# A graph network's dense passes: VectorE's residual step moved to the head of the last pass's round, and the result stores of all dense passes issued from ScalarE's queue

## The chip, the cores and the metric

One core of a Trainium2 chip runs the whole program in one launch. The time is device microseconds (us) of one execution; the time of the kernel before is the median of three runs. One further execution was recorded by the hardware profiler, and every trace number below comes from it.

## What is computed

Four graph layers follow one another on 50000 nodes of 128 features, with 12500 edges. Each layer ends in a residual sum and a normalization over the features. Cut to what matters:

```python
edge_index = jnp.stack([src, dst])
x = layernorm(x + L0(x, ...))   # edge network with softplus, segment sum, node network, batch norm
x = layernorm(x + L1(x, ...))   # concat(x, mean of neighbours) @ W.T + b
x = layernorm(x + L2(x, ...))   # relu(x @ W_self.T + b + mean of relation messages)
x = layernorm(x + L3(x, ...))   # below
# L3, the node part:
h    = relu(xc @ W1[:d] + xn @ W1[d:] + b1)
mask = sigmoid(h @ W2 + b2)
agg  = segment_sum(mask / (segment_sum(mask)[row] + 1e-09) * xn, row)
emb  = where(deg > 0, 0.5 * x + 0.5 * agg, x)
out  = relu(emb @ Wl + bl)
```

## The kernel before

Each layer is an edge stage (`edges0`, `edges12`, `edges3`: gather the rows of the edges' ends, form messages, scatter-add them into a table in device memory) and a dense pass over all nodes (`dense0` to `dense3`). Stages are separated by a barrier of all engines. Only the dense passes are changed.

A dense pass walks over U = 49 units of 1024 nodes: 128 partitions with K = 8 rows of 128 features each, so one unit is a 128x1024 float32 tile of 512 KB. Every engine runs its own in-order program, written out by hand as a software pipeline: in round t an engine works on unit t for one step, on unit t-1 for the next, and so on, and waits on semaphores for what the others give it. A DMA is issued from an engine's queue in that engine's program order, so a wait in front of it holds whatever that engine issues behind it. All loads and all stores of the dense passes are issued by SyncE (SP).

- `dense0` has two loops. The first (lines 571 to 599 on SP's side, PE L617 and L626, ScalarE L657 and L660, VectorE L699 and L707) loads `tb`, turns it on TensorE, takes exp and log on ScalarE, forms `hb` on VectorE (L699) and stores it to `hidden` (SP L593), while TensorE and VectorE collect statistics for the batch norm. The second loads `xt` (L582) and `hs` (L584, from `hidden`), forms the product into one of four PSUM pairs (PE L640, L642, L645), squares it (ScalarE L671), sums (VectorE L732), takes the root (ScalarE L676, L681), scales into `xo` (VectorE L739) and stores it (SP L603). Here SP's round u is: load of unit u+3, which waits for the product of unit u-1 (`y_mm`), then the wait for `y_done` of unit u and its store.
- `dense1` loads `xs` (L1094) and `tb` (L1097), turns `xs` on TensorE, multiplies; GpSimd (POOL) scales the table part (L1119), VectorE adds (L1184), and the class `Norm` normalizes: `act_square` (L1016), `dve_sum` (L1023), `act_root` (L1029, L1034), `dve_scale` (L1040). Store: SP L1101.
- `dense2` is the same with a relu and a second residual sum `y` (L1316) and a second turning and centring product on TensorE. Store: SP L1218.
- `dense3`: POOL forms `kept` (L1385) and `part` (L1387) in one go; VectorE adds them to `emb` (L1471); TensorE turns `emb`, multiplies it by `wl` into the single PSUM pair `zp`; VectorE forms `y` = relu(zp) + xs (L1479); TensorE turns `y` and multiplies by `centring` into `yp`; then `Norm`. Store: SP L1366.

In `dense3` the round t of each engine has this order. TensorE: turn `emb` (t-2), product `z` (t-3), turn `y` (t-5), product `yp` (t-6). ScalarE: copy `ef` (t-2), root (t-7), copy `yf` (t-5), square (t-6). VectorE: `has` and `deg` (t), sum (t-7), `keep` and `inv` (t), `emb` (t-1), `y` (t-4), scale (t-7). POOL: `kept`, `part` (t). `z` needs `y` of the unit before it, since both use the one pair `zp`.

Buffers: `hb`, `xo`, `xt`, `hs` and `dense0`'s `tb` have four slots, `tb` five elsewhere, `xs` five, seven and eight in the three later passes.

Of the kernel before, what the change touches and what calls it, by code (L numbers as in the profile page):

```python
# [5 lines left out]
ALU = mybir.AluOpType  # L6
# [23 lines left out]
def rows_of(u):  # L30
    return P if u < U - 1 else LAST
# [513 lines left out]
def dense0(nc, m, a):  # L545

    with ExitStack() as ctx:  # L547
# [24 lines left out]
        @block.sync  # L572
        def _(sp):
            def load(u):
                if u >= 4:
                    sp.wait_ge(*z_mm.at(u - 3))
                sp.dma_start(tb[u % 4][0:rows_of(u), :, :], unit_rows(m.table[0], u)).then_inc(*tb_in.up(u))

            def load_x(u):
                if u >= 4:  # L580
                    sp.wait_ge(*y_mm.at(u - 3))
                sp.dma_start(flat(xt[u % 4][:, :, :]), a["xt"][u]).then_inc(*xt_in.up(u))  # L582
                n = 4 * rows_of(u)
                sp.dma_start(hs[u % 4][:, :, 0:n], m.hidden[u].rearrange("p (h n) -> p h n", h=2)[:, :, 0:n]  # L584
                             ).then_inc(*hs_in.up(u))
            for u in range(3):
                load(u)
            for u in range(U):
                if u + 3 < U:
                    load(u + 3)  # L590
                n = 4 * rows_of(u)
                sp.wait_ge(*z_done.at(u + 1))
                sp.dma_start(m.hidden[u].rearrange("p (h n) -> p h n", h=2)[:, :, 0:n], hb[u % 4][:, :, 0:n]  # L593
                             ).then_inc(*hb_out.up(u))
            for i in range(4):
                sp.wait_ge(*hb_out.at(max(u for u in range(U) if u % 4 == i)))
            for u in range(3):
                load_x(u)
            for u in range(U):
                if u + 3 < U:  # L600
                    load_x(u + 3)
                sp.wait_ge(*y_done.at(u + 1))
                sp.dma_start(unit_rows(m.x[1], u), xo[u % 4][0:rows_of(u), :, :]).then_inc(*xo_out.up(u))  # L603
            for i in range(4):
                sp.wait_ge(*xo_out.at(max(u for u in range(U) if u % 4 == i)))

# [42 lines left out]
        @block.scalar  # L649
        def _(act):  # L650
            nc.scalar.preload_act_table_set(TABLES)
            for t in range(U):
                n = 4 * rows_of(t)
                act.wait_ge(*z_mm.at(t + 1))
# [3 lines left out]
                                     ACT.Exp).then_inc(*z_exp.up())  # L658
                act.wait_ge(*z_exp.at(t + 1))
                nc.scalar.activation(soft[t % 3][:, :, 0:n], soft[t % 3][:, :, 0:n], ACT.Ln, bias=1.0).then_inc(*z_ln.up())  # L660
            act.wait_ge(*var_done.at(1))
            nc.scalar.activation(c["log"], c["var"], ACT.Ln, bias=m.eps[:, :]).then_inc(*log_done.up())
            act.wait_ge(*log_done.at(1))
            nc.scalar.activation(c["rstd"], c["log"], ACT.Exp, scale=-0.5).then_inc(*std_done.up())
            for t in range(U + 2):
# [6 lines left out]
                if t >= 1 and t - 1 < U:  # L672
# [6 lines left out]
                    if u >= 2:  # L679
                        act.wait_ge(*y_done.at(u - 1))  # L680
                    nc.scalar.activation(rs[u % 2][0:n, :], lg[u % 2][0:n, :], ACT.Exp, scale=-0.5).then_inc(*y_std.up())  # L681

        @block.vector
        def _(dve):
# [359 lines left out]
def wide(ap):  # L1044
    return ap.rearrange("p (r n) -> p r n", r=K)
# [26 lines left out]
def dense1(nc, m, a):  # L1072

    with ExitStack() as ctx:
# [14 lines left out]
        def _(sp):  # L1089
            def load(u):  # L1090
# [4 lines left out]
                if u >= 5:  # L1095
                    sp.wait_ge(*part_done.at(u - 4))
                sp.dma_start(tb[u % 5][0:n, :, :], unit_rows(m.table[1], u)).then_inc(*tb_in.up(u))  # L1097

            def store(u):
                sp.wait_ge(*nm.done.at(u + 1))  # L1100
                sp.dma_start(unit_rows(m.x[2], u), xo[u % 4][0:rows_of(u), :, :]).then_inc(*xo_out.up(u))  # L1101
            for u in range(4):
                load(u)
            for t in range(U + 4):
                if t + 4 < U:
                    load(t + 4)
                if t >= 4:
                    store(t - 4)
            for i in range(4):
                sp.wait_ge(*xo_out.at(max(u for u in range(U) if u % 4 == i)))  # L1110

# [26 lines left out]
        @block.scalar  # L1138
        def _(act):
            nc.scalar.preload_act_table_set(TABLES)  # L1140
            for t in range(U + 3):
                if t < U:
                    n = rows_of(t)
                    act.wait_ge(*turned.at(t + 1))
# [6 lines left out]
                    nm.act_square(act, u, flat(y[u % 5][0:rows_of(u), :, :]))  # L1151
                if 0 <= t - 3 < U:
                    nm.act_root(act, t - 3, m.eps)

        @block.vector
        def _(dve):
# [31 lines left out]
def dense2(nc, m, a):  # L1188

    with ExitStack() as ctx:  # L1190
# [15 lines left out]
        def _(sp):  # L1206
            def load(u):
# [4 lines left out]
                if u >= 5:  # L1212
                    sp.wait_ge(*part_done.at(u - 4))
                sp.dma_start(tb[u % 5][0:n, :, :], unit_rows(m.table[2], u)).then_inc(*tb_in.up(u))

            def store(u):
                sp.wait_ge(*nm.done.at(u + 1))
                sp.dma_start(unit_rows(m.x[3], u), xo[u % 4][0:rows_of(u), :, :]).then_inc(*xo_out.up(u))  # L1218
            for u in range(4):
                load(u)  # L1220
            for t in range(U + 5):
                if t + 4 < U:
                    load(t + 4)
                if t >= 5:
                    store(t - 5)
            for i in range(4):
                sp.wait_ge(*xo_out.at(max(u for u in range(U) if u % 4 == i)))

# [41 lines left out]
        @block.scalar  # L1270
        def _(act):
            nc.scalar.preload_act_table_set(TABLES)
            for t in range(U + 6):
                if t < U:
                    n = rows_of(t)
# [13 lines left out]
                if 0 <= t - 4 < U:  # L1289
                    u = t - 4  # L1290
                    act.wait_ge(*y_mm.at(u + 1))
                    nm.act_square(act, u, yp[u % 2][0:rows_of(u), :])

        @block.vector
        def _(dve):
# [39 lines left out]
def dense3(nc, m, a, out):  # L1335

    with ExitStack() as ctx:
# [16 lines left out]
        def _(sp):  # L1354
            def load(u):
# [4 lines left out]
                if u >= 5:  # L1360
                    sp.wait_ge(*part_done.at(u - 4))
                sp.dma_start(tb[u % 5][0:n, :, :], unit_rows(m.table[3], u)).then_inc(*tb_in.up(u))

            def store(u):
                sp.wait_ge(*nm.done.at(u + 1))
                sp.dma_start(unit_rows(out, u), xo[u % 4][0:rows_of(u), :, :]).then_inc(*xo_out.up(u))  # L1366
            for u in range(4):
                load(u)
            for t in range(U + 7):
                if t + 4 < U:  # L1370
                    load(t + 4)
                if t >= 7:
                    store(t - 7)
            for i in range(4):
                sp.wait_ge(*xo_out.at(max(u for u in range(U) if u % 4 == i)))

# [45 lines left out]
        @block.scalar  # L1422
        def _(act):
            nc.scalar.preload_act_table_set(TABLES)
            for t in range(2, U + 8):
                if 0 <= t - 2 < U:
                    u = t - 2
# [14 lines left out]
                if 0 <= t - 6 < U:  # L1442
                    u = t - 6
                    act.wait_ge(*y_mm.at(u + 1))
                    nm.act_square(act, u, yp[u % 2][0:rows_of(u), :])

        @block.vector
        def _(dve):
            for t in range(U + 8):
                if t < U:  # L1450
                    n = rows_of(t)
                    dve.wait_ge(*tb_in.at(t))
# [12 lines left out]
                if 0 <= t - 1 < U:  # L1465
# [3 lines left out]
                    if u >= 2:  # L1469
                        dve.wait_ge(*e_turned.at(u - 1))  # L1470
                    nc.vector.tensor_tensor(emb[u % 2][0:n, :, :], part[u % 2][0:n, :, :], kept[u % 2][0:n, :, :], ALU.add  # L1471
                                            ).then_inc(*emb_done.up())
                if 0 <= t - 4 < U:
                    u = t - 4
                    n = rows_of(u)
                    dve.wait_ge(*z_mm.at(u + 1))
                    if u >= 2:
                        dve.wait_ge(*y_turned.at(u - 1))  # L1478
                    nc.vector.scalar_tensor_tensor(y[u % 2][0:n, :, :], wide(zp[0:n, :]), 0.0, xs[u % 8][0:n, :, :],  # L1479
                                                   ALU.max, ALU.add).then_inc(*y_part.up())  # L1480
                if 0 <= t - 7 < U:
                    u = t - 7
                    n = rows_of(u)
# [96 lines left out]
```

## Time and profile before

| what | value |
|---|---|
| median of 3 runs | 3309.36 us (3302.26 to 3316.78) |
| the profiled execution | 3314.87 us |
| its span, first to last instruction | 3312.8 us |
| TensorE / TensorE weight load busy | 2110.8 / 1883.5 us |
| VectorE / ScalarE / GpSimd busy | 1485.1 / 842.0 / 1702.5 us |
| mean granted TensorE clock | 0.82 of full speed |
| DMA | 599.92 MB, mean 181 GB/s |

The five loops of the dense passes lie, by the first and last instruction that touch their tiles, in about these stretches of the span: `dense0` first loop 571 to 722 us, second loop 722 to 992, `dense1` 1350 to 1568, `dense2` 1947 to 2248, `dense3` 2709 to 3303. Busy shares over the whole span mix stages with different limits; each loop has to be read by itself. In the rows of a timeline, a bracket such as [0.89 <-DVE d_y L1184] says how long the engine was idle before the instruction and what ended that. PEclk is the TensorE clock that was granted, 1.00 being 2.4 GHz and 0.50 being 1.2 GHz.

### The profile page before, as it was taken

How to read it: one execution, taken by the hardware profiler on the slowest of the kernel's cores; microseconds unless marked ns; L12 is line 12 of the kernel's file. 1: busy time of each engine (PE TensorE's matmuls, PEld its weight loads, DVE VectorE, ACT ScalarE, POOL GpSimd, SP SyncE). 2: the span in 40 equal slices, each digit the busy share in tenths (PEclk: the TensorE clock that was granted, in tenths of full speed). 3: DMA queues.
4: the chain of work that ended last, by engine and by line, in shares of the span. 5: the costliest groups of instructions: out<-in, count | busy, mean ns of one | idle time of the engine just before them, and what ended most of it. 6: DMA issues, size and time to landing. Idle time of an engine off the chain costs nothing. (4 is left out here: it accounts for less than half of the span.)

```text
span 3312.8 us, 37920 instructions
## 1 busy us (share of the span) xinstructions
PE 2110.8 (64%) x14181; PEld 1883.5 (57%) x14181; DVE 1485.1 (45%) x2454; ACT 842.0 (25%) x1388; POOL 1702.5 (51%) x1188
## 2 busy tenths in 40 slices
PE   3991433978873445675677769994445436666665
PEld 3880322547773445575577769993434326666665
DVE  4550111864441121598455538882111125555554
ACT  0120111742220000464000025652111112222222
POOL 4644886000005778565577744445777764333331
PEclk9995766989996666898899989997677667777777
DMA  5999433968875653797566558753333344444431
GB/s 168 353 328 354 68 56 54 379 266 304 309 263 190 154 152 62 283 388 273 163 167 172 129 166 281 276 205 80 61 61 58 55 126 135 135 135 135 135 107 56
DMA packets 224308, 599.92 MB, mean 181 GB/s; under 512 B 33412, under 2 KB 88020, under 8 KB 215680
## 3 DMA queue, kind: packets, MB, share of 16 engines
q1 hardware_dynamic: 148992, 532.84, 44.7%
q0 software_dynamic: 75136, 64.66, 13.3%
q8 instruction: 115, 1.88, 0.2%
q14 instruction: 65, 0.53, 0.0%
HBM read 337.29 MB, written 260.09 MB: 180 GB/s over the span
## 5 line engine op out<-in xcount | busy, mean ns | idle before, releaser
L319 POOL DMA_INDIRECT table<-e_sums,all_lidx_src x294 | 467.2, 1589 | 176.7 <-issue 83.5
L290 PE MATMUL pair<-e_msg,e_same 128*128 128x132 f32 (+2 forms) x1944 | 316.1, 332 | 44.1 <-issue 39.1
L290 PEld LDWEIGHTS pair<-e_msg,e_same 128*128 128x128 f32 (+1 forms) x1944 | 305.1, 244 | 60.7 <-issue 58.1
L789 POOL DMA_INDIRECT e_gx<-x,all_ids_dst x98 | 96.6, 986 | 469.9 <-POOLq L547 440.3
L1023 DVE TENSOR_REDUCE d_ss<-d_sq 128x8 f32<-128x1024 f32 (+1 forms) x147 | 178.6, 1215 | 317.8 <-ACT d_sq L1016 317.8
L1385 POOL TENSOR_TENSOR d_kept<-d_xs,d_keep 128x1024 f32<-128x1024 f32 (+1 forms) x49 | 134.8, 2752 | 325.1 <-DVE d_inv L1464 325.1
L257 DVE SCALAR_TENSOR_TENSOR e_same<-e_krow,all_key_src,all_mask 128x128 f32<-128x128 f32 (+4 forms) x294 | 142.2, 542 | 177.4 <-PE pair L290 99.1
L1236 POOL TENSOR_TENSOR d_part<-d_tb,d_inv 128x1024 f32<-128x1024 f32 (+1 forms) x49 | 133.8, 2732 | 153.5 <-DVE d_inv L1309 153.5
L1067 PEld LDWEIGHTS pair<-all_w_self,d_xf 128*128 128x128 f32 (+1 forms) x1568 | 207.0, 192 | 7.2
L1067 PE MATMUL pair<-all_w_self,d_xf 128*128 128x128 f32 (+1 forms) x1568 | 207.7, 276 | 0.0
L302 ACT COPY e_sums<-pair 128x264 f32<-128x264 f32 (+1 forms) x196 | 64.6, 380 | 535.8 <-PE pair L290 517.9
L810 PE MATMUL pair<-all_wrel,e_masked 128*128 128x128 f32 x1568 | 190.1, 284 | 13.6 <-DVE e_masked L868 13.5
L319 POOL DMA_INDIRECT table<-e_sums,all_lidx_dst x98 | 160.3, 1636 | 71.7 <-ACT e_sums L302 46.9
L810 PEld LDWEIGHTS pair<-all_wrel,e_masked 128*128 128x128 f32 x1568 | 186.3, 200 | 17.9 <-DVE e_masked L868 17.5
L819 PE MATMUL pair<-all_ident,e_gx 128*128 128x128 f32 x196 | 43.4, 360 | 238.4 <-DMA e_gx<-x,all_ids_dst 161.0
L1067 PE MATMUL pair<-all_centring,d_yf 128*128 128x128 f32 (+1 forms) x1568 | 191.3, 275 | 2.5 <-DVE d_xo L1040 2.5
L923 PE MATMUL pair<-all_ident,e_gx 128*128 128x128 f32 x196 | 53.0, 422 | 207.4 <-DMA e_gx<-x,all_ids_src 116.3
L1067 PEld LDWEIGHTS pair<-all_centring,d_yf 128*128 128x128 f32 (+1 forms) x1568 | 182.6, 191 | 3.0 <-ACT d_yf L1441 1.4
L1067 PEld LDWEIGHTS pair<-all_wl,d_ef 128*128 128x128 f32 (+1 forms) x784 | 172.7, 303 | 11.4
L1119 POOL TENSOR_TENSOR d_part<-d_tb,d_inv 128x1024 f32<-128x1024 f32 (+1 forms) x49 | 132.2, 2697 | 83.4 <-DVE d_inv L1170 83.4
L1065 PE MATMUL pair<-all_blrows,all_ones 128*128 128x512 bf16 (+1 forms) x98 | 58.2, 594 | 183.1 <-DVE d_y L1479 183.1
L857 DVE COPY e_msg<-pair 128x512 f32<-128x512 f32 (+2 forms) x52 | 34.1, 660 | 306.9 <-PE pair L807 156.3
(192 smaller groups left out, 4810.0 us busy)
## 6 DMA issues: line engine op xcount, KB each, us to landing
table<-all_zero SPq DMA_DIRECT2D x66, 1188.0 KB
d_tb<-table SPq DMA_DIRECT2D x144, 528.0 KB, 5.7
x<-d_xo SPq DMA_DIRECT2D x144, 512.0 KB, 3.7
d_xs<-x SPq DMA_DIRECT2D x144, 512.0 KB, 5.1
e_xt<-in_xt SPq DMA_DIRECT2D x49, 512.0 KB, 7.5
d_xt<-in_xt SPq DMA_DIRECT2D x49, 512.0 KB, 5.4
table<-e_z SPq DMA_DIRECT2D x48, 512.0 KB, 5.2
d_tb<-table SPq DMA_DIRECT2D x48, 512.0 KB, 5.7
```

What stands on the lines that cost most here:

```text
L257: last = nc.vector.scalar_tensor_tensor(self.same[g % 2][0:n, i, 0:w], self.krow[g % 3][0:n, 0:w], self.key[0:n, c:c + 1], m.mask[0:n, (3 ...
L290: last = nc.tensor.matmul(m.bank[j // 2][0:n, (j % 2) * w:(j % 2) * w + w], self.same[g % 2][0:sizes[i], i, j * P:j * P + n], self.msg[g % ...
L302: last = self.nc.scalar.copy(self.sums[g % self.depth][:, 2 * i:2 * i + 2, 0:w], self.m.bank[i][:, 0:2 * w].rearrange("p (c n) -> p c n", ...
L319: pool.indirect_dma_start(out=self.table[:, :], out_offset=index(self.lidx[0:n, c:c + 1]), in_=self.sums[g % self.depth][0:n, j, :], in_of ...
L789: pool.indirect_dma_start(out=gx[g % 4][0:n, j, :], out_offset=None, in_=m.x[layer][:, :], in_offset=ids_at(ids, g, j, n)).then_inc(*gx_in ...
L810: last = nc.tensor.matmul(at, masked[g % 2][:, r, j * P:j * P + n], m.wrel[:, r, :], start=(r == 0), stop=(r == R - 1))
L1023: self.nc.vector.tensor_reduce(self.ss[u % 2][0:n, :], self.sq[u % 2][0:n, :, :], X, ALU.add).then_inc(*self.summed.up())
L1065: nc.tensor.matmul(half, m.ones3[:, 0:n], rows[:, :], start=True, stop=False)
L1067: last = nc.tensor.matmul(half[:, j * D:(j + 1) * D], columns[:, h, j * n:(j + 1) * n], weight[:, :], start=(rows is None), stop=(rows is ...
L1119: nc.gpsimd.tensor_tensor(part[u % 3][0:n, :, :], tb[u % 5][0:n, :, 0:D], inv[u % 2][0:n, :].unsqueeze(2).to_broadcast([n, K, D]), ALU.mul ...
L1236: nc.gpsimd.tensor_tensor(part[u % 3][0:n, :, :], tb[u % 5][0:n, :, 0:D], inv[u % 2][0:n, :].unsqueeze(2).to_broadcast([n, K, D]), ALU.mul ...
L1385: nc.gpsimd.tensor_tensor(kept[u % 2][0:n, :, :], xs[u % 8][0:n, :, :], keep[u % 2][0:n, :].unsqueeze(2).to_broadcast([n, K, D]), ALU.mult)
```

## The change

Two things are done.

1. In `dense3`, VectorE's step `y` (t-4) moves from its place behind `emb` (t-1) to the head of the round, ahead of `has`, `deg`, sum, `keep`, `inv` and `emb`.
2. In all dense passes the stores move from SP's program to ScalarE's. In `dense0` the stores to `hidden` (`keep`) stand behind the log of two units later, the stores to `x1` two rounds later, behind the root. In `dense1`, `dense2` and `dense3` store (t-5), (t-6) and (t-8) stand at the end of ScalarE's round t. Each has its wait for the finished tile in front of it. SP keeps the loads with their waits for free slots, and the final waits for the last stores.

No arithmetic instruction is added or removed; the number and size of the DMAs stay the same.

```diff
@@ dense0, SyncE, both loops
                 if u + 3 < U:
                     load(u + 3)
-                n = 4 * rows_of(u)
-                sp.wait_ge(*z_done.at(u + 1))
-                sp.dma_start(m.hidden[u].rearrange("p (h n) -> p h n", h=2)[:, :, 0:n], hb[u % 4][:, :, 0:n]
-                             ).then_inc(*hb_out.up(u))
...
                     load_x(u + 3)
-                sp.wait_ge(*y_done.at(u + 1))
-                sp.dma_start(unit_rows(m.x[1], u), xo[u % 4][0:rows_of(u), :, :]).then_inc(*xo_out.up(u))
@@ dense0, ScalarE
+            def keep(u):
+                n = 4 * rows_of(u)
+                act.wait_ge(*z_done.at(u + 1))
+                act.dma_start(m.hidden[u].rearrange("p (h n) -> p h n", h=2)[:, :, 0:n], hb[u % 4][:, :, 0:n]
+                              ).then_inc(*hb_out.up(u))
+
+            def store(u):
+                act.wait_ge(*y_done.at(u + 1))
+                act.dma_start(unit_rows(m.x[1], u), xo[u % 4][0:rows_of(u), :, :]).then_inc(*xo_out.up(u))
...
                 nc.scalar.activation(soft[t % 3][:, :, 0:n], soft[t % 3][:, :, 0:n], ACT.Ln, bias=1.0).then_inc(*z_ln.up())
+                if t >= 2:
+                    keep(t - 2)
+            keep(U - 2)
+            keep(U - 1)
...
                     nc.scalar.activation(rs[u % 2][0:n, :], lg[u % 2][0:n, :], ACT.Exp, scale=-0.5).then_inc(*y_std.up())
+                if 0 <= t - 2 < U:
+                    store(t - 2)
@@ dense1 (dense2 and dense3 alike, with t - 6 and t - 8)
-            def store(u):
-                sp.wait_ge(*nm.done.at(u + 1))
-                sp.dma_start(unit_rows(m.x[2], u), xo[u % 4][0:rows_of(u), :, :]).then_inc(*xo_out.up(u))
             for u in range(4):
                 load(u)
-            for t in range(U + 4):
-                if t + 4 < U:
-                    load(t + 4)
-                if t >= 4:
-                    store(t - 4)
+            for u in range(4, U):
+                load(u)
...
+            def store(u):
+                act.wait_ge(*nm.done.at(u + 1))
+                act.dma_start(unit_rows(m.x[2], u), xo[u % 4][0:rows_of(u), :, :]).then_inc(*xo_out.up(u))
-            for t in range(U + 3):
+            for t in range(U + 5):
...
                     nm.act_root(act, t - 3, m.eps)
+                if 0 <= t - 5 < U:
+                    store(t - 5)
@@ dense3, VectorE
             for t in range(U + 8):
+                if 0 <= t - 4 < U:
+                    u = t - 4
+                    n = rows_of(u)
+                    dve.wait_ge(*z_mm.at(u + 1))
+                    if u >= 2:
+                        dve.wait_ge(*y_turned.at(u - 1))
+                    nc.vector.scalar_tensor_tensor(y[u % 2][0:n, :, :], wide(zp[0:n, :]), 0.0, xs[u % 8][0:n, :, :],
+                                                   ALU.max, ALU.add).then_inc(*y_part.up())
                 if t < U:
...
-                if 0 <= t - 4 < U:
-                    u = t - 4
-                    n = rows_of(u)
-                    dve.wait_ge(*z_mm.at(u + 1))
-                    if u >= 2:
-                        dve.wait_ge(*y_turned.at(u - 1))
-                    nc.vector.scalar_tensor_tensor(y[u % 2][0:n, :, :], wide(zp[0:n, :]), 0.0, xs[u % 8][0:n, :, :],
-                                                   ALU.max, ALU.add).then_inc(*y_part.up())
```

## Rows read from the trace of the kernel before

**Rows 1.** Busy time by engine, granted clock, DMA share and rate, one stretch per loop.

```profile
core 0: us, PE busy (x) PEld busy (x) DVE busy (x) ACT busy (x) POOL busy (x), PEclk, DMA share, GB/s
600.00:620.00 20.00, 19.18 (x86) 11.04 (x85) 17.95 (x22) 14.94 (x15) 0.00 (x0) 1.00 1.00 384
...
840.00:880.00 40.00, 31.51 (x262) 30.34 (x263) 18.80 (x16) 10.63 (x24) 0.00 (x0) 1.00 0.84 300
...
1440.00:1480.00 40.00, 31.40 (x254) 28.70 (x253) 40.00 (x51) 24.24 (x40) 27.67 (x10) 1.00 1.02 387
...
2100.00:2200.00 100.00, 100.00 (x873) 98.70 (x872) 82.26 (x105) 60.22 (x88) 47.38 (x18) 1.00 0.80 277
...
2860.00:2960.00 100.00, 65.17 (x415) 61.30 (x413) 52.28 (x69) 30.04 (x44) 38.15 (x17) 0.80 0.40 128
```

**Rows 2.** Waits within dense3: who waited for whom, us in total, times, longest.

```profile
PE pair L1065 <- DVE d_y L1479: 183.1, 46, 5.0
```

**Rows 3.** Chain that ended last, one round of dense3: start, us, what.

```profile
2959.75 1.23 DVE d_y L1479
...
2961.11 0.59 PE pair L1065
...
2967.68 1.04 ACT d_sq L1016
...
2971.15 1.23 DVE d_y L1479
```

**Rows 4.** Timeline of dense3, VectorE and POOL in the same round: start, us, engine.

```profile
2957.34 1.22 DVE L1023 TENSOR_REDUCE d_ss<-d_sq 128x8 f32<-128x1024 f32 x1 [6.28 <-ACT d_sq L1016]
2958.47 0.16 DVE L1463 TENSOR_SCALAR d_keep<-d_has 128x8 f32<-128x8 f32 x1
...
2958.66 1.17 DVE L1471 TENSOR_TENSOR d_emb<-d_part,d_kept 128x1024 f32<-128x1024 f32 x1
2958.82 2.77 POOL L1385 TENSOR_TENSOR d_kept<-d_xs,d_keep 128x1024 f32<-128x1024 f32 x1 [7.87 <-DVE d_inv L1464]
...
2961.55 1.89 POOL L1387 TENSOR_TENSOR d_part<-d_tb,d_inv 128x1024 f32<-128x1024 f32 x1
2962.01 1.45 DVE L1455 TENSOR_SCALAR d_has<-d_tb 128x8 f32<-128x8 f32 x1
```

**Rows 5.** Instructions of tile d_y: ns min/median/max, first and last start in us.

```profile
L1316 DVE SCALAR_TENSOR_TENSOR d_y<-d_z,d_xs x49: 1171/1173/1217, 1960.3 to 2234.7; 128x1024 f32<-128x1024 f32 x48, 106x1024 f32<-106x1024 f32 x1
L1479 DVE SCALAR_TENSOR_TENSOR d_y<-pair,d_xs x49: 1214/1217/1225, 2735.6 to 3289.6; 128x1024 f32<-128x1024 f32 x48, 106x1024 f32<-106x1024 f32 x1
```

**Rows 6.** Timeline of dense1, one POOL instruction and its wait.

```profile
1452.60 2.77 POOL L1119 TENSOR_TENSOR d_part<-d_tb,d_inv 128x1024 f32<-128x1024 f32 x1 [1.34 <-DVE d_inv L1170]
```

**Rows 7.** Waits of SP's queue in the second loop of dense0.

```profile
SPq L603 <- DVE d_xo L739: 185.2, 49, 21.9
```

**Rows 8.** Waits of TensorE for data in the second loop of dense0.

```profile
PE pair L640 <- DMA d_hs<-hidden: 41.9, 31, 3.2
```

**Rows 9.** DMA issues: times, KB each, median us from issue to landing.

```profile
x<-d_xo SPq DMA_DIRECT2D x144, 512.0 KB, 3.7
...
d_hs<-hidden SPq DMA_DIRECT2D x48, 512.0 KB, 6.3
```

**Rows 10.** Timeline, second loop of dense0, first matmul of each half of one unit.

```profile
856.84 0.38 PE L640 MATMUL pair<-d_crows,all_ones 128*128 128x512 bf16 x1 [2.27 <-DMA d_hs<-hidden]
...
858.83 0.38 PE L640 MATMUL pair<-d_crows,all_ones 128*128 128x512 bf16 x1
```

**Rows 11.** Instructions of tile d_xo, second loop of dense0, and a store's issue.

```profile
L739 DVE TENSOR_TENSOR d_xo<-pair,d_rs x49: 1211/1214/1216, 747.0 to 989.3; 128x1024 f32<-128x1024 f32 x48, 106x1024 f32<-106x1024 f32 x1
...
L1101 SPq DMA_DIRECT2D x<-d_xo x49: 245/319/3781, 1371.5 to 1566.3; - x49
```

**Rows 12.** Timeline, ScalarE in the first loop of dense0, idle before its exp.

```profile
646.55 1.02 ACT L657 ACTIVATE d_soft<-pair 128x1024 f32<-128x1024 f32 x1 [0.47 <-PE pair L617]
```

**Rows 13.** Timeline, ScalarE in dense2, idle before its second copy.

```profile
2104.81 1.01 ACT L1288 COPY d_yf<-pair 128x1024 f32<-128x1024 f32 x1 [1.10 <-PE pair L1056]
```

More of the change, by code:

```diff
@@ L1214, in load @@
                 sp.dma_start(tb[u % 5][0:n, :, :], unit_rows(m.table[2], u)).then_inc(*tb_in.up(u))
-            def store(u):
-                sp.wait_ge(*nm.done.at(u + 1))
-                sp.dma_start(unit_rows(m.x[3], u), xo[u % 4][0:rows_of(u), :, :]).then_inc(*xo_out.up(u))
             for u in range(4):
                 load(u)
[L1221 to L1225, printed above, removed]
+            for u in range(4, U):
+                load(u)
             for i in range(4):
@@ L1272, in _, with store @@
             nc.scalar.preload_act_table_set(TABLES)
+            def store(u):
+                act.wait_ge(*nm.done.at(u + 1))
+                act.dma_start(unit_rows(m.x[3], u), xo[u % 4][0:rows_of(u), :, :]).then_inc(*xo_out.up(u))
             for t in range(U + 6):
@@ L1292, in _ @@
                     nm.act_square(act, u, yp[u % 2][0:rows_of(u), :])
+                if 0 <= t - 6 < U:
+                    store(t - 6)
         @block.vector
@@ L1362, in load @@
                 sp.dma_start(tb[u % 5][0:n, :, :], unit_rows(m.table[3], u)).then_inc(*tb_in.up(u))
-            def store(u):
-                sp.wait_ge(*nm.done.at(u + 1))
-                sp.dma_start(unit_rows(out, u), xo[u % 4][0:rows_of(u), :, :]).then_inc(*xo_out.up(u))
             for u in range(4):
                 load(u)
[L1369 to L1373, printed above, removed]
+            for u in range(4, U):
+                load(u)
             for i in range(4):
@@ L1424, in _, with store @@
             nc.scalar.preload_act_table_set(TABLES)
+            def store(u):
+                act.wait_ge(*nm.done.at(u + 1))
+                act.dma_start(unit_rows(out, u), xo[u % 4][0:rows_of(u), :, :]).then_inc(*xo_out.up(u))
             for t in range(2, U + 8):
@@ L1445, in _ @@
                     nm.act_square(act, u, yp[u % 2][0:rows_of(u), :])
+                if 0 <= t - 8 < U:
+                    store(t - 8)
         @block.vector
```

## The prediction, made before the changed kernel was run

> **What bounds the kernel now.** I read the table of stretches first, one stretch per dense loop, since the change touches only these [rows 1]. In the first loop of dense0 the DMA share is 1.00 at 384 GB/s and TensorE is busy for 19.18 of 20 us: full on both. In the second loop nothing is full: TensorE 31.5 of 40 us, DMA 0.84 at 300 GB/s, so something else sets the pace. In dense1 VectorE is busy for all of the 40 us and the DMA share is 1.02. In dense2 TensorE is busy for 100 of 100 us at clock 1.00. In dense3 no engine is above 66%, DMA is at 0.40, and the granted clock is 0.80. So two loops have slack: dense3, and dense0's second.
>
> *dense3.* The tile view gives the pace: `y` starts 49 times between 2735.6 and 3289.6, that is 48 steps in 554.0 us, 11.54 us each [rows 5]. The waits say that TensorE stands for 183.1 us, 46 times, until `y` is there [rows 2]. The chain shows why, in one round of 11.40 us [rows 3]: `y` at 2959.75, product from 2961.11 on, turn and centring product, square at 2967.68, and the next `y` only at 2971.15. Its input was ready long before. It stands on VectorE behind the sum of that square, behind `keep`, `inv` and `emb` [rows 4]: from the sum's start at 2957.34 to `y` at 2959.75 are 2.41 us. So each unit's `y` waits for the square that TensorE could only deliver after the product which needed the previous `y`: the loop closes once per unit.
>
> *dense0, second loop.* `xo` starts from 747.0 to 989.3, 48 steps, 5.05 us each [rows 11]. SP waits in front of the store for 185.2 us, 49 times [rows 7], and behind that wait stand the loads of the unit three ahead. TensorE waits 31 times, 41.9 us in all, for `hs` [rows 8]. The loop: `xo` of unit u-1, store, loads of u+3, 6.3 us of landing [rows 9], product, and, as the pipeline is written, another unit's product, square, sum and `xo`. With the issues of 1.5 us, 8 us for two products, 3.5 us for square, sum and `xo`, that is about 19 to 20 us for four units: the 5 us seen.
>
> **The change, part by part.**
>
> *1. `y` at the head of the round (dense3).* Nothing is added. `y` (t-4) now stands ahead of the sum (t-7); what it waits for, `z` (t-4) and the turn of `y` (t-6), TensorE finishes a round earlier. The old loop now spans two rounds: from `y` to the end of the square that follows it 8.97 us (2959.75 to 2968.72, rows 3), then sum, `keep`, `inv`, `emb` 2.41 us and the scale of about 1.13 us (it now stands between `emb` and `y`): 12.5 us for two units, 6.3 us per unit at today's clock. At full clock TensorE's part of it (2961.11 to 2967.68, 6.6 us) shrinks by the present 0.80 to 5.3 us, and the loop to some 5.6 us per unit. So this loop is no longer the bound, and two others come next:
> - TensorE's own work. dense2 has the same matmuls per unit (two turnings, one product with bias, one centring product) and is full on TensorE: 1960.3 to 2234.7 in 48 steps is 5.72 us [rows 5, 1].
> - VectorE and POOL. `inv` (t) releases POOL; `has` (t+1) does not finish before POOL's `part` (t); the sum and `inv` (t+1) stand behind it. From the start of `kept` to the end of `part` are 2958.82 to 2963.44, 4.62 us [rows 4]. dense1 has the same tail (deg, sum, reciprocal) and shows 1.34 us between one POOL instruction and the next [rows 6]; dense3 has two more small instructions, `has` and `keep`, at most 0.16 us each. That gives 6.0 to 6.3 us; I take 6.15.
>
> What the rows show of the lock between the two engines: `has` takes 1.45 us for 128x8 elements and ends at 2963.46, with `part` at 2963.44; `kept` takes 2.77 us beside `emb` and `part` 1.89 us without a partner [rows 4]. The Trainium skill, page "SBUF — State Buffer", section "Who interferes with whom", says that a VectorE instruction with two SBUF inputs, or in a two-port mode, and a GpSimd instruction that reads SBUF take one shared port in turn, each for its whole length. By that rule `y` and the scale, which read PSUM, pass beside POOL, and nothing is added to 6.15; without it one would fear that more VectorE work beside POOL makes both POOL instructions 2.77 us long, which is a rival below.
>
> So 6.15 us, from the VectorE-POOL loop, with TensorE idle for 0.4 us per unit. Saved: 48 x (11.54 - 6.15) = 259 us. The ends: 5.72 us (279 us saved), if the tail runs under TensorE's work; 7.0 us (218 us saved), the rival's value. Start and drain of the pass keep their length. Loads: 1.59 MB per 6.15 us are 259 GB/s, below dense2's 277 [rows 1].
>
> *2. Stores off SP.* What SP gains: loads wait for free slots only. In the first loop of dense0 and in dense1 the DMA engines and TensorE or VectorE are full already, in dense2 TensorE is [rows 1]: no gain, and none in dense3 either, where slots are many. In dense0's second loop the load of u+3 now goes out when product u-1 is done: issue 1.2, landing 6.3, product 4.0, so 11.5 us for four units, 2.9 each, no longer the bound. Next: TensorE, whose halves follow each other in 1.99 us (856.84 to 858.83) [rows 10], 4.0 us per unit; and DMA, 1.57 MB per unit: at the 385 GB/s of the full loops 4.1 us, at this loop's own ratio (300 GB/s at 0.84, so 357 at full) 4.4 us. I take 4.3, since this mix of two loads and a store is what the second figure measured: 48 x (5.05 - 4.3) = 36 us saved. Ends: 50 us (at 4.0) and nothing.
>
> The rule against it: the Trainium skill, page "DMA: Bandwidth & Descriptors", section "Issuing engines are not separate DMA queues", has DMAs of all issuing engines on the same 16 engines, so a second issuer saves only sequencer time. By it alone this part would bring nearly nothing; the gain I count comes from the wait on SP, not from bandwidth. It is a rival with its own chance.
>
> *3. Stores on ScalarE.* The trace has no DMA issued from ScalarE. The nearest rows are SP's: 245 ns at least, 319 median, 3781 at most for a store [rows 11]. I take 0.32 us. Below nothing it can't be, for ScalarE issued none before. The waits in front cost nothing: each store stands a round or more behind its scale on VectorE, and ScalarE has just waited for a later unit's sum. What is queued behind it is the next round's first copy or exp, for which TensorE waits. In the first loop of dense0 ScalarE was idle for 0.47 us before its exp even where TensorE set the pace [rows 12]: 0.32 fits. dense1: ScalarE busy 24.2 of 40 us; dense2: 1.10 us idle before its second copy [rows 13]; dense3: 30 of 100 us. So nothing on the path, as long as an issue is below about 0.5 us in the first loop, and below 1 us elsewhere. The stores go out later, by up to a round, into four slots; landing takes 3.7 us [rows 9], and the slot is wanted four rounds (16 us and more) after its scale. Only for `hb` is it tight: store behind the log two units later, slot wanted 2 x 2.7 us on, landing of 4 to 5 us; the loop it belongs to spans more units, so a late one is absorbed. I take 0, with 10 us either way for how two queues share the DMA engines in the two full loops.
>
> **Sum.** Profiled execution 3314.9 - 259 - 36 = 3020 us. It lay 5.5 us above the median of the three runs; against the median, 3014 us.
>
> **Rivals.**
> - *B, the stores bring nothing*: dense0's second loop stays at 5.05 us, since two queues drain no faster or its transfers take longer when they overlap more (for it: its high share at 300 GB/s; against: SP's 185 us of waits). 3014 + 36 = 3050.
> - *C, the clock doesn't follow*: TensorE's work at today's 0.80 is 65.17 of 100 us [rows 1], 7.5 us per unit. Saved 194 instead of 259 us: 3079. Against it, dense2, as busy, has 1.00. If the clock stayed at its lower level throughout (1.2 GHz, 11.5 us of work), nothing would be won in dense3, and 3273 be left.
> - *D, POOL is slower beside more VectorE work*: 2 x 2.77 + 1.34 + 0.16 = 7.0 us: saved 218, so 3055. For it: dense1's POOL instruction, with VectorE never idle, takes 2.77 us [rows 6, 1].
> - *E, slower*: issuing a DMA blocks ScalarE while the DMA rings are full. Its price at the 3.78 us of the longest store [rows 11], with ScalarE's own work of 2.0, 1.3, 2.5, 3.4 and 3.5 us per unit (its busy shares in rows 1 by the steps): first loop 5.8 instead of 2.7 (1.05 MB at 384 GB/s; +152), second 5.1 (+2), dense1 6.3 instead of 4.1 (2.77 + 1.34, rows 6; +107), dense2 7.2 instead of 5.7 (+73), dense3 7.3 (-204): +130, 3439. It decides from about 3.3 us per issue on, where the sum is zero. Against it: the median of 319 ns in dense1 at a DMA share of 1.02.
> - *F, the new order doesn't help*: `y` at the head waits for TensorE and holds the sum behind it, dense3 keeps 11.5 us: only the 36 us, 3273. Against it: TensorE has finished `z` (t-4) a round before.
>
> **Chances.** A, the forecast, 0.69 (its own range 2981 to 3040); B 0.12; C 0.07 (its worst case 0.01 of it); D 0.06; E 0.03; F 0.03. The range 2985 to 3075 takes in A, B and D. A difference of 0.5% is about what a measurement of this kernel can tell from none. Faster by more: 0.95; within: 0.02; slower: 0.03 (E).
>
> **What would show it.** In the changed profile: spacing of the `y` steps near 6.15 us; clock near 1.00 in dense3; `has` still ending with `part`; TensorE no longer waiting for `y` for more than some tenths; POOL's idle time before `kept` down from 7.87 to about 1.5 us. In dense0's second loop: spacing of `xo` 4.1 to 4.4 us, DMA share near 1, no TensorE waits on `hs` of 2 us. ScalarE's store issues at 0.3 us, the first loop, dense1 and dense2 unchanged in length. Wrong would be: a clock near 0.8 in dense3, `kept` and `part` both at 2.77, ScalarE's issues above 0.5 us in the first loop.

## The result, and the profile after

The changed kernel takes 2984.54 us (median of 4 runs, 2980.55 to 2993.88), the kernel before 3310.4 us (4 runs). The ratio is 0.902, with a 95% interval of 0.899 to 0.905: 326 us off. The forecast was 3014 us, 30 us above the result. The result lies inside the forecast's own range of 2981 to 3040 us, and right at the lower edge of the stated range of 2985 to 3075: 0.5 us below it, less than the runs' spread. The profiled execution took 2980.55 us, its span 2978.5 us.

The stretches of the five loops, to be read against [rows 1]; columns as there:

```profile
core 0: us, PE busy (x) PEld busy (x) DVE busy (x) ACT busy (x) POOL busy (x), PEclk, DMA share, GB/s
600.00:620.00 20.00, 20.00 (x96) 12.44 (x95) 18.95 (x24) 15.95 (x16) 0.00 (x0) 1.00 1.02 407
...
820.00:860.00 40.00, 40.00 (x342) 39.26 (x341) 23.52 (x21) 14.21 (x30) 0.00 (x0) 1.00 1.02 397
...
1400.00:1440.00 40.00, 32.06 (x258) 29.56 (x259) 40.00 (x51) 25.20 (x40) 26.60 (x11) 1.00 1.02 391
...
2800.00:2900.00 100.00, 96.72 (x822) 92.34 (x822) 100.00 (x131) 56.53 (x82) 76.18 (x33) 1.00 0.77 260
```

TensorE is now full in both loops of dense0, at 407 and 397 GB/s. dense3 went from 65 to 97 us of TensorE work per 100 us, and its clock from 0.80 to 1.00.

First and last starts of the instructions that pace each loop, from the tile views of the changed kernel (line, duration in ns, starts in us):

```profile
L708 DVE SCALAR_TENSOR_TENSOR d_hb<-d_soft,pair x49: 1020/1203/1222, 576.1 to 708.0; 128x1024 f32<-128x1024 f32 x48, 128x848 f32<-128x848 f32 x1
...
L748 DVE TENSOR_TENSOR d_xo<-pair,d_rs x49: 1215/1215/1215, 736.1 to 925.2; 128x1024 f32<-128x1024 f32 x48, 106x1024 f32<-106x1024 f32 x1
...
L1192 DVE TENSOR_TENSOR d_y<-pair,d_part x49: 1208/1211/1225, 1294.5 to 1495.5; 128x1024 f32<-128x1024 f32 x48, 106x1024 f32<-106x1024 f32 x1
...
L1462 DVE SCALAR_TENSOR_TENSOR d_y<-pair,d_xs x49: 1202/1208/1224, 2664.3 to 2952.2; 128x1024 f32<-128x1024 f32 x48, 106x1024 f32<-106x1024 f32 x1
```

Each is 48 steps. Beside the same instructions of the kernel before (its starts 578.7 to 718.5 in the first loop and 1361.5 to 1559.4 in dense1; the others in [rows 11] and [rows 5]):

| loop | before, us per step | after | 48 steps |
|---|---|---|---|
| dense0, first | 2.91 | 2.75 | -8 us |
| dense0, second | 5.05 | 3.94 | -53 us |
| dense1 | 4.12 | 4.19 | +3 us |
| dense2 | 5.72 | 5.72 | 0 |
| dense3 | 11.54 | 6.00 | -266 us |

That is 324 of the 334 us between the two spans. The other 10 us lie in the edge stages and in the starts and ends of passes, where the change has no part that I could name; single profiles of equal code differ there by some us. From the last `xo` of dense0 to the first `y` of dense1, for instance, it is 372.2 us before, 369.3 after, and between 363.9 and 377.5 in the seven kernels of the experiments with the same edge stage and the last unit uncut. The unchanged second loop of dense0 differs as well: 5.05 us per step here, 4.87 in another profile of the same code (below).

One round of dense3, VectorE, GpSimd and ScalarE in the timeline of the changed kernel:

```profile
2799.26 0.19 DVE L1478 RECIPROCAL d_inv<-d_deg 128x8 f32<-128x8 f32 x1
...
2799.37 1.17 DVE L1485 TENSOR_TENSOR d_emb<-d_part,d_kept 128x1024 f32<-128x1024 f32 x1
2799.53 2.77 POOL L1385 TENSOR_TENSOR d_kept<-d_xs,d_keep 128x1024 f32<-128x1024 f32 x1 [1.49 <-DVE d_inv L1478]
...
2801.59 1.21 DVE L1462 SCALAR_TENSOR_TENSOR d_y<-pair,d_xs 128x1024 f32<-128x1024 f32 x1
...
2801.91 1.03 ACT L1025 ACTIVATE d_sq<-pair 128x1024 f32<-128x1024 f32 x1 [0.78 <-PE pair L1076]
2801.92 0.34 ACTq L1428 DMA_DIRECT2D out<-d_xo  x1
2802.26 1.89 POOL L1387 TENSOR_TENSOR d_part<-d_tb,d_inv 128x1024 f32<-128x1024 f32 x1
2802.72 1.45 DVE L1469 TENSOR_SCALAR d_has<-d_tb 128x8 f32<-128x8 f32 x1
...
2804.17 1.20 DVE L1032 TENSOR_REDUCE d_ss<-d_sq 128x8 f32<-128x1024 f32 x1
...
2805.64 2.77 POOL L1385 TENSOR_TENSOR d_kept<-d_xs,d_keep 128x1024 f32<-128x1024 f32 x1 [1.49 <-DVE d_inv L1478]
```

This is the loop that the forecast named, start of `kept` to start of `kept` in 6.11 us: `kept` 2.77, `part` to 2804.15, then 1.49 us in which GpSimd waits for the sum, `keep` and `inv`. `y` passes beside GpSimd. `has` still ends with `part` (2804.17 and 2804.15), as in [rows 4]. GpSimd's idle time fell from 7.87 to 1.49 us. In the waits, TensorE stands for 8.3 us for `y` where it stood for 183.1 [rows 2].

### The profile page after: what moved, and what is told of

The parts are those of the page before. It is cut to its first block and busy times, and to the rows that moved or that the text cites. A ratio compares the mean times of both kernels' runs of the same rounds, so it can differ in the third digit from the quotient of the medians.

```text
span 2978.5 us, 37920 instructions
## 1 busy us (share of the span) xinstructions
PE 1988.1 (67%) x14181; PEld 1781.3 (60%) x14181; DVE 1480.4 (50%) x2454; ACT 846.5 (28%) x1388; POOL 1704.8 (57%) x1188
## 5 line engine op out<-in xcount | busy, mean ns | idle before, releaser
L290 PE MATMUL pair<-e_msg,e_same 128*128 128x132 f32 (+2 forms) x1944 | 307.1, 326 | 44.6 <-issue 40.2
L290 PEld LDWEIGHTS pair<-e_msg,e_same 128*128 128x128 f32 (+1 forms) x1944 | 296.6, 239 | 60.9 <-issue 58.6
L828 PEld LDWEIGHTS pair<-all_ident,e_gx 128*128 128x128 f32 x196 | 27.5, 176 | 258.8 <-DMA e_gx<-x,all_ids_dst 172.4
```

What stands on the lines that cost most here:

```text
L290: last = nc.tensor.matmul(m.bank[j // 2][0:n, (j % 2) * w:(j % 2) * w + w], self.same[g % 2][0:sizes[i], i, j * P:j * P + n], self.msg[g % ...
L828: last = nc.tensor.transpose(turn[:, j * P:j * P + n], gx[g % 4][0:n, j, :], m.ident[0:n, 0:n])
```

## Experiments

The theory has two parts. *Theory 1*: the two edits add up; in dense3 GpSimd's two instructions and the VectorE row behind them are the new bound; in dense0 the gain is the wait that stood in front of loads, not the second queue. *Theory 2* came up on the way: the last unit of each pass, 106 partitions instead of 128, costs time of its own. Unless another kernel is named, a "-" line is one of the changed kernel.

### Each part alone

Only VectorE's order (base: the kernel before):

```diff
@@ dense3, vector
             for t in range(U + 8):
+                (y step of unit t - 4)
                 if t < U:
...
-                (y step of unit t - 4)
```

> The kernel before with VectorE's step y at the head of dense3's round, all stores left on SyncE's queue. Theory 1 (the old loop closed over the sum; VectorE and GpSimd are the next bound, and the stores' queue has no part in it): y steps 6.1 us apart as in the changed kernel, about 266 us off the kernel before, 3310 - 266 = 3044 us; both loops of dense0 as before (2.91 and 5.05 us per unit). Rival (in dense3 the in-order store on SyncE's queue would also hold back loads once the round is short): y steps clearly above 6.2 us, a time above 3055 us.

```profile
L1456 DVE SCALAR_TENSOR_TENSOR d_y<-pair,d_xs x49: 1204/1208/1226, 2717.4 to 3004.9; 128x1024 f32<-128x1024 f32 x48, 106x1024 f32<-106x1024 f32 x1
```

3044.69 us against 3313.42 us of the kernel before on the same chip, ratio 0.919 (0.918 to 0.921). From the tile view, 5.99 us per step. So 269 us, and the stores' queue has no part in dense3. Theory 1 holds, its rival falls. One expectation missed: the first loop kept its pace (2.90 us per step), but the second, expected at 5.05, took 4.87 (744.4 to 978.2), in an execution that was 11 us faster than the median of this kernel. Against this profile the second loop's gain would be 45 us instead of 53; the 65 us by which the next kernel's median is lower fit the 53.

Only the stores moved (the changed kernel with `y` back behind `emb`):

> The kernel before with the stores of all dense passes on ScalarE's queue, dense3's order left alone. Theory 1 (the parts add): dense3 keeps 11.5 us per unit; dense0's first loop 2.75 us per unit (8 us won), its second 3.94 us (53 us won), dense1 and dense2 within 3 us of before: about 3310 - 60 = 3250 us. Rival (part of the gain in dense0 only comes with the other part, or dense3 gains from the stores too): a sum of the two parts' gains that misses the 326 us of both together by more than 15 us.

```profile
L748 DVE TENSOR_TENSOR d_xo<-pair,d_rs x49: 1211/1214/1214, 739.0 to 928.0; 128x1024 f32<-128x1024 f32 x48, 106x1024 f32<-106x1024 f32 x1
```

3248.71 us, ratio 0.981 (0.979 to 0.982), 65 us; first loop 2.77 us per step, second loop 3.94, dense1 4.20, dense3 11.52. 269 + 65 = 334 us against 326 us for both together: the parts add within the runs' spread.

### Is it the wait, or the second queue?

From the kernel before, all stores stay with SyncE and move behind the next loads:

```diff
@@ dense0, sync
             for u in range(U):
                 if u + 3 < U:
                     load(u + 3)
-                sp.wait_ge(*z_done.at(u + 1))
-                (store of unit u to hidden)
+                if u >= 1:
+                    keep(u - 1)
+            keep(U - 1)
...
                 if u + 3 < U:
                     load_x(u + 3)
-                sp.wait_ge(*y_done.at(u + 1))
-                (store of unit u to x1)
+                if u >= 2:
+                    store(u - 2)
```

> The kernel before with all stores still on SyncE's queue, but in dense0 each store stands later: in the first loop behind the load of four units on, one unit late, in the second loop two units late, so that the wait in front of it no longer holds a load. Theory 1 (the gain in dense0 is the wait that stood in front of the loads, not a second queue): second loop 3.9 to 4.1 us per unit, first loop 2.6 to 2.8, about 3250 us. Rival (the second queue itself makes the transfers faster): second loop 4.4 us or more at a rate below 370 GB/s, first loop still at 2.9, about 3280 us or more.

The tile and the stretch views of this kernel:

```profile
L749 DVE TENSOR_TENSOR d_xo<-pair,d_rs x49: 1214/1214/1215, 735.6 to 924.7; 128x1024 f32<-128x1024 f32 x48, 106x1024 f32<-106x1024 f32 x1
```

```profile
600.00:620.00 20.00, 20.00 (x96) 12.48 (x95) 18.72 (x24) 15.94 (x16) 0.00 (x0) 1.00 1.02 417
...
820.00:860.00 40.00, 39.63 (x335) 39.26 (x341) 23.52 (x21) 14.21 (x30) 0.00 (x0) 1.00 1.01 389
```

3241.93 us, ratio 0.979 (0.978 to 0.981), at least as good as the stores on ScalarE. The second loop takes 3.94 us per step with one queue too, the first 2.69. What held the loop was the store's wait in front of the loads, 185 us of SyncE's time before [rows 7]. TensorE's waits for `hs`, 41.9 us before [rows 8], are gone in both kernels. The Trainium skill, page "DMA: Bandwidth & Descriptors", section "Issuing engines are not separate DMA queues", says that a second issuing engine saves only the time to issue; the runs agree. The first loop also went from 384 to 417 GB/s in this run, with one queue. And dense1 takes 4.10 us per step here, against 4.20 with the stores on ScalarE: it waits 3.52 us for its last load instead of 8.22. So before the last unit is dealt with (below), the second queue costs some us rather than bringing any.

### What bounds dense3 now

The sum ahead of `has` and `deg`:

```diff
@@ dense3, vector, behind y
+                if 0 <= t - 7 < U:
+                    nm.dve_sum(dve, t - 7)
                 if t < U:
                     (has, deg)
-                if 0 <= t - 7 < U:
-                    nm.dve_sum(dve, t - 7)
```

> The changed kernel with VectorE's sum (t-7) ahead of has and deg (t) in dense3, behind y. Theory 1 (dense3 now runs at the pace of GpSimd's two instructions, then has, deg, sum, keep, inv in a row; with the sum under GpSimd's work this row is 1.1 us shorter, 5.0 us, and TensorE with 5.72 us sets the pace): y steps 5.7 to 5.8 us, TensorE busy for nearly the whole time, some 13 us less than the changed kernel, about 2971 us. Rival (TensorE or the chain over y is the bound already, and GpSimd's idle time is only waiting): y steps stay at 6.0 us, 2984 us.

```profile
L1462 DVE SCALAR_TENSOR_TENSOR d_y<-pair,d_xs x49: 1211/1214/1225, 2674.0 to 2946.9; 128x1024 f32<-128x1024 f32 x48, 106x1024 f32<-106x1024 f32 x1
```

```profile
2800.00:2900.00 100.00, 99.06 (x853) 98.67 (x870) 87.01 (x142) 60.40 (x89) 79.76 (x36) 1.00 0.81 278
```

5.69 us per step, TensorE 99 of 100 us busy: the pace of dense2. 2973.33 us, ratio 0.897 (0.896 to 0.898), 11 us below the changed kernel by the medians, 15 by the steps of dense3. GpSimd's loop was the bound, and with the sum under GpSimd's work TensorE is. VectorE was not the bound, though it read 100 of 100 us busy in the changed kernel: of the 1.45 us of each `has` some 1.3 are waiting for the end of `part` (unhindered it takes 0.16 us, in the next run), and here VectorE reads 87.

GpSimd's `kept` left out from unit 2 on:

```diff
+                if u < 2:
+                    (kept product on GpSimd)
-                (kept product on GpSimd)
```

> The changed kernel with GpSimd's kept product left out in dense3 but for the first two units, so its output is not the reference's; VectorE's order stays. Theory 1 (GpSimd's two instructions and the row behind them, 6.11 us, are the bound): GpSimd's part of the loop falls by 1.9 us to 4.2 us, TensorE's 5.72 us become the bound, y steps 5.7 to 5.8 us; VectorE's has, no longer blocked as long, falls below 1.45 us. Rival (the chain over y and the square is the bound): y steps stay near 6.0 us.

```profile
L1463 DVE SCALAR_TENSOR_TENSOR d_y<-pair,d_xs x49: 1211/1215/1225, 2670.2 to 2943.6; 128x1024 f32<-128x1024 f32 x48, 106x1024 f32<-106x1024 f32 x1
```

5.70 us per step, and `has` takes 160 ns at the median instead of 1452. The one instruction left, `part`, now runs beside `emb` and takes 2.77 us, where the two had taken 4.66: GpSimd's part of the loop is 1.89 us shorter, as expected. That gives what hiding the sum gave, and no more. One run, 2971.59 us.

`y` ahead of the sum, but behind `has` and `deg`:

```diff
@@ dense3, vector
-                (y)
                 (has, deg)
+                (y)
                 (sum)
```

> The changed kernel with y (t-4) not at the head of dense3's VectorE round but behind has and deg, still ahead of the sum. Theory 1 (y must not only be ahead of the sum: at the head it runs while GpSimd works, for it takes no port that GpSimd holds; behind has it stands in the row from GpSimd's end to its next start): 1.1 us more per unit than the changed kernel's 6.00 to 6.11, 7.1 to 7.2 us, about 52 us more, 3037 us. Rival (all that counts is that y is ahead of the sum): y steps as in the changed kernel, 6.0 to 6.1 us.

The expectation of theory 1 was wrong: 2976.59 us in one run and 5.89 us per step (2665.3 to 2948.2), no slower than the changed kernel. Its timeline shows why:

```profile
2802.01 2.77 POOL L1385 TENSOR_TENSOR d_kept<-d_xs,d_keep 128x1024 f32<-128x1024 f32 x1 [1.37 <-DVE d_inv L1478]
...
2804.07 0.73 DVE L1461 TENSOR_SCALAR d_has<-d_tb 128x8 f32<-128x8 f32 x1
2804.72 0.16 DVE L1462 TENSOR_SCALAR d_deg<-d_tb 128x8 f32<-128x8 f32 x1
2804.74 1.90 POOL L1387 TENSOR_TENSOR d_part<-d_tb,d_inv 128x1024 f32<-128x1024 f32 x1
2804.80 1.21 DVE L1470 SCALAR_TENSOR_TENSOR d_y<-pair,d_xs 128x1024 f32<-128x1024 f32 x1
```

Without `y` before it, `has` comes early enough to wait for `kept` instead of `part`: it takes 0.73 us and gets in between GpSimd's two instructions, and `y` runs under `part` again. So to break the old loop `y` has to be ahead of the sum, and nothing more: the place at the very head is not what brings the gain. My row from GpSimd's end to its next start had left out that `has` itself moves. The Trainium skill, page "SBUF — State Buffer", section "Who interferes with whom", has the shared port held for a whole instruction by whoever comes first; this and the 1.45 us of `has` in the changed kernel agree.

### The last unit

In the changed kernel the last unit is waited for in two loops. Timeline rows of the first instruction that needs it, in dense0's first loop and in dense1:

```profile
702.65 1.35 PEld L611 LDWEIGHTS pair<-all_ident,d_tb 106*128 106x128 f32 x8 [7.35 <-DMA d_tb<-table]
```

```profile
1489.70 0.17 DVE L1169 TENSOR_SCALAR d_deg<-d_tb 106x8 f32<-106x8 f32 x1 [7.51 <-DMA d_tb<-table]
```

```profile
1485.00:1489.00 4.00, 0.00 (x0) 0.00 (x0) 0.00 (x0) 0.00 (x0) 0.00 (x0) 0.94 0.13 53
```

The load of the second was issued at 1466.41 us and is used at 1489.70: 23 us, where others land in about 6. Near its end only 0.13 of the DMA engines' time is in use, about two of sixteen, at 53 GB/s. The last unit's two loads are 861 KB, which at that rate take some 17 us (an estimate). In the kernel before, dense1 waited 4.41 us for the same load; that is the 3 us that dense1 lost:

```profile
1553.62 0.17 DVE L1161 TENSOR_SCALAR d_deg<-d_tb 106x8 f32<-106x8 f32 x1 [4.41 <-DMA d_tb<-table]
```

The Trainium skill, page "DMA: Bandwidth & Descriptors", section "Why a DMA increments its semaphore by 16 and not by 1", says that a DMA from SyncE or ScalarE runs on the largest number of engines up to 16 that divides its outer sizes; for 106 that is 2, and 2 of 16 is 0.125, as the row shows.

The DMAs of 106 partitions cut in two (the waits for the last unit's tiles then count both; these lines are left out here):

```diff
+def move(eng, dst, src, n, slot, u):
+    cuts = [(0, n)] if n == P else [(0, 96), (96, n)]
+    for lo, hi in cuts:
+        eng.dma_start(dst[lo:hi], src[lo:hi]).then_inc(*slot.up(u))
...
-                sp.dma_start(tb[u % 5][0:n, :, :], unit_rows(m.table[1], u)).then_inc(*tb_in.up(u))
+                move(sp, tb[u % 5], unit_rows(m.table[1], u), n, tb_in, u)
```

> The changed kernel; the DMAs of the last unit of each dense pass, which move 106 partitions in one piece, are each cut into one of 96 and one of 10 partitions, loads and stores. Theory 2 (the last unit's DMAs run on few of the 16 DMA engines: the DMA share is 0.11 while dense1 waits for its last load, 7.5 us, and 7.35 us in dense0's first loop; the last store takes 11 us against 3.7 to 6): both waits fall to below 2 us, the last store of each pass lands some 5 us sooner, together about 30 us off the changed kernel's 2984, 2954 us. Rival (they are late because they queue behind other transfers): waits stay above 5 us, 2984 us.

```profile
L714 DVE SCALAR_TENSOR_TENSOR d_hb<-d_soft,pair x49: 1020/1203/1223, 576.8 to 700.5; 128x1024 f32<-128x1024 f32 x48, 128x848 f32<-128x848 f32 x1
...
L1198 DVE TENSOR_TENSOR d_y<-pair,d_part x49: 1205/1211/1225, 1275.3 to 1469.3; 128x1024 f32<-128x1024 f32 x48, 106x1024 f32<-106x1024 f32 x1
...
L111 ACTq DMA_DIRECT2D out<-d_xo x50: 338/338/1286, 2652.2 to 2927.6; - x50
```

2938.17 us, ratio 0.889 (0.887 to 0.891): 46 us off the changed kernel, more than the 30 expected. Both waits for the last load are gone. The first loop falls to 2.58 us per step (8 us), dense1 to 4.04 (7 us). The last store now starts at 2927.6 in a span of 2930.8, 3.2 us from its end; in the changed kernel it started at 2967.4 of 2978.5, 11.1 us. At the ends of the other three passes ScalarE's idle time, from its last root to the first instruction of the next stage, fell from 13.0, 13.6 and 12.5 us to 5.3, 5.9 and 5.0. At the four pass ends together that is 31 us; I had put 5 us on each. Theory 2 holds, and its rival, that the DMAs only queue behind others, falls.

### The sum first in dense1 as well

The same exchange in dense1 (sum ahead of `deg`), on top of the one in dense3:

> The changed kernel with the sum ahead of the small port-taking steps in dense3 and in dense1. Theory 1 (dense1's 4.11 us are GpSimd's 2.77 us and the 1.34 us row behind it, in which the sum can be hidden): dense1's steps fall until the DMA engines bound them, 1.59 MB per unit at the 405 to 417 GB/s that dense0's first loop now shows, 3.8 to 3.95 us; with dense3 at 5.7 us about 2973 - 10 = 2963 us. Rival (dense1 is DMA bound at 387 GB/s already): steps stay at 4.1 us, 2973 us.

```profile
1320.00:1360.00 40.00, 34.18 (x280) 32.28 (x284) 39.65 (x54) 28.03 (x43) 30.57 (x11) 1.00 1.03 418
```

```profile
1476.24 0.17 DVE L1171 TENSOR_SCALAR d_deg<-d_tb 106x8 f32<-106x8 f32 x1 [15.37 <-DMA d_tb<-table]
```

2965.22 us against 3307.89, ratio 0.897 (0.895 to 0.899): by the ratio not to be told from the kernel with the sum first in dense3 alone. The rate rose to 418 GB/s, so 387 GB/s was not the engines' limit. The expected 3.8 to 3.95 us per step were missed: the last load did not get faster, and the pass now waited 15.37 us for it. That makes 4.00 us per step instead of 4.19, most of the gain given back.

### All of it together, with two queues and with one

The changed kernel with the sum first in both passes and the last unit's DMAs cut:

> The changed kernel with both finds: the last unit's DMAs cut in two, and the sum first in dense3 and dense1. Theory 2 (in the run with the sum first in dense1 the rate rose to 418 GB/s, but the last load, then 15.4 us late, took most of it back; cut in two it no longer does): dense1's steps 3.7 us on average, dense3's 5.7, dense0's 2.6 and 3.94; 2938 - 15 - 16 = 2907 us. Rival (the wait for the last load was the price of the higher rate): dense1 stays at 4.0 us, some 2922 us.

```profile
L1198 DVE TENSOR_TENSOR d_y<-pair,d_part x49: 1216/1218/1225, 1274.9 to 1452.9; 128x1024 f32<-128x1024 f32 x48, 106x1024 f32<-106x1024 f32 x1
...
L1468 DVE SCALAR_TENSOR_TENSOR d_y<-pair,d_xs x49: 1211/1215/1225, 2607.1 to 2880.7; 128x1024 f32<-128x1024 f32 x48, 106x1024 f32<-106x1024 f32 x1
```

2910.01 us against 3311.95, ratio 0.879 (0.878 to 0.880): 3.71 us per step in dense1, 5.70 in dense3. This is faster than both kernels of the case. What sets dense1's 3.71 us is open: VectorE is busy for 39.6 of 40 us there, and the DMA share is 1.03.

The same with all stores on SyncE's queue (in dense0 late, as above):

> The same steps, with every store on SyncE's queue as in the kernel before (in dense0 one and two units late, so that its wait holds no load). Theory 1 (the second queue is worth nothing by itself, only the place of the wait is): within 6 us of the kernel with the stores on ScalarE's queue, all five loops' steps within 0.05 us of it. Rival (two queues keep the DMA engines fuller where they are the bound, in dense1): dense1's steps longer by 0.1 us or more, 5 us or more in the time.

```profile
L1200 DVE TENSOR_TENSOR d_y<-pair,d_part x49: 1211/1218/1225, 1279.6 to 1456.6; 128x1024 f32<-128x1024 f32 x48, 106x1024 f32<-106x1024 f32 x1
```

2908.20 us, ratio 0.879 (0.877 to 0.880), dense1 at 3.69 us: no difference, even where the rate is 418 GB/s. The second queue is worth nothing here, and with the last unit cut it costs nothing either.

## Why the forecast found both bounds, and was 30 us too high

- **What bounds the kernel before**: the two loops with slack were the right ones. dense3's loop over the sum was the bound (`y` ahead of it, alone, brings 269 us), and so was the store's wait in dense0's second loop (moved within one queue, it brings the 53 us).
- **`y` at the head, 259 us forecast, 266 measured.** The step was 6.15 us; measured 6.11 in the middle and 6.00 on average. The tail of 1.34 + 0.16 us came out as 1.49. TensorE's clock went to 1.00, so rival C (3079) fell; `part` stayed at 1.89 us, so D (3055) and F (3273) fell.
- **Stores off SyncE, second loop, 36 us forecast, 53 measured.** The mis-sized term is the DMA bound of 4.3 us per unit: I scaled 300 GB/s by the share of 0.84 to 357 GB/s and took the loops at 385 GB/s as full. The same mix ran at 397 GB/s, and TensorE, busy for 40 of 40 us and with no wait for `hs` left, set the pace with 3.94 us. My end of 4.0 us was also a little high: 48 steps of 3.94 us gain 53, not 50 us.
- **First loop, 0 us forecast, 8 measured.** The same mistake: a DMA share of 1.00 at 384 GB/s was read as a bound. It ran at 407 GB/s, and at 417 with one queue. Between 600 and 700 us TensorE's weight load had waited 36 times, 23.8 us in all, for `tb`. That was not a sign of full DMA engines but of loads held behind stores: with the stores late on the same queue it waits 0.5 us, with the stores on ScalarE not at all.
- **dense1, 0 forecast, +3 us.** The last load landed later, with the stores on the second queue; the forecast had no term for the last unit, in either kernel.
- **Stores on ScalarE: 0 us, right.** An issue takes 326 ns at the median and 587 at most (table below); rival E (3439), which needs 3.3 us, fell. Rival B (3050), that the stores bring nothing, fell with 53 us, though the reason behind it, that a second queue brings nothing, was right.
- **Rival E's sum** is a little high: with its own rounded steps the four prices and the gain come to +125 us, 3434 instead of 3439, which changes nothing in the argument.

Terms: 259 + 36 = 295 us forecast, 326 measured: 7 more in dense3, 17 more in the second loop, 8 in the first, 3 less in dense1, the rest outside the loops. Apart from dense1's 3 us every miss is to the same side, so little cancelled; 25 of the 31 us are the two loops of dense0, whose DMA engines the forecast took for full at 357 and 385 GB/s.

## To carry to other kernels

An in-order engine's step whose input is ready must not stand behind a step that waits for the outcome of what the first one starts; look for it where no engine is full and two engines wait for each other once per unit. A wait in front of a store holds every load behind it on the same queue: issue it later on that queue, and another queue may not be needed. A DMA share near 1 does not show that the rate is at its limit (here it read 1.02 at 387 GB/s and 1.03 at 418), and a last tile of fewer partitions has to be read by itself: its loads, its store, and the wait at the end of the pass.

## What was not expected of the hardware

- The issue of a DMA by ScalarE runs beside its own activation. In the first loop of dense0 and in dense1 of the changed kernel:

```profile
651.43 1.06 ACT L663 ACTIVATE d_soft<-d_soft 128x1024 f32<-128x1024 f32 x1
651.44 0.33 ACTq L649 DMA_DIRECT2D hidden<-d_hb  x1
```

```profile
1402.19 0.21 ACT L1043 ACTIVATE d_rs<-d_lg 128x8 f32<-128x8 f32 x1
1402.19 0.33 ACTq L1146 DMA_DIRECT2D x<-d_xo  x1
...
1402.62 1.01 ACT L1153 COPY d_xf<-pair 128x1024 f32<-128x1024 f32 x1 [0.22 <-PE pair L1076]
```

  Behind the 1.06 us log it costs nothing; behind the 0.21 us root the next copy starts 0.43 us after the root, where it started 0.12 us after it in the kernel before. The row puts ScalarE's last 0.22 us of idle time down to TensorE. But the same gap stands in the kernel with all steps together and the stores on ScalarE, where no wait is named for it, and it is gone in the one that differs only in having the stores on SyncE's queue. The pass has room for it: 3.71 and 3.69 us per step.

| stores issued by ScalarE | ns, min/median/max |
|---|---|
| `hidden`, L649 | 326/326/587 |
| `x1`, L654 | 321/326/482 |
| `x2`, L1146 | 257/326/347 |
| `x3`, L1277 | 252/327/331 |
| `out`, L1428 | 264/338/379 |

- The DMA engines moved 418 GB/s in dense1 at a share of 1.03, where they had moved 387 GB/s at 1.02 [rows 1]. Why the share reads the same is open.
- A DMA of 106 partitions ran on about two engines, by the share of 0.13: 23 us passed between the issue of one of 437 KB and its use. With such DMAs cut into 96 and 10 partitions the program ends 3.2 us after its last store is issued instead of 11.1.
